# A chunk's late ScalarE work in another order in a Mamba and mixture-of-experts kernel on eight cores

## The chip, the cores and the metric

The kernel runs on all 8 cores of one Trainium2 chip. The time is that of the slowest core in device microseconds, as the median of several runs; before the change it is 1646.54 us (3 runs, 1645.25 to 1647.68).

## The reference, cut to what matters

```python
# x: (1, 4096, 256). Mamba block, then attention and a mixture of 8 experts.
x_ssm, z = split(layernorm(x) @ in_proj_w.T)           # 512 channels each
x_ssm = silu(causal_conv4(x_ssm) + conv_b)
dt, B, C = split(x_ssm @ x_proj_w.T)
delta = softplus(dt @ dt_proj_w.T + dt_proj_b)
def step(h, inp):                                      # over 4096 tokens, 16 states
    dA = exp(delta_t[:, :, None] * A[None, :, :])
    h = dA * h + (delta_t * x_t)[:, :, None] * B_t[:, None, :]
    return h, einsum('bds,bs->bd', h, C_t)
y = (scan(step) + x_ssm * Dp) * silu(z)
out = y @ out_proj_w.T + residual
# then: x1 = x + layernorm(out); src = layernorm(x1); q, k, v from src;
# softmax attention of 16 heads; top-2 experts; two more layer norms
```

## The kernel before

Every core computes the whole Mamba stage; attention and the experts come after it and are split over the cores. The Mamba stage walks 8 chunks of 512 tokens (c), each in 16 units (s), one for each state; a unit has four tiles of 128 channels. For each tile ScalarE writes a decay into one of two PSUM banks (L1010), and VectorE scans with it (L708); once a unit VectorE forms the next unit's input from a broadcast row that TensorE writes into the bank ROW (L670, L1268), GpSimd multiplies the states by C (L563), and TensorE adds them up (L1290). Each engine runs its instructions in program order, and the rest of a chunk's work is put between these tiles: the next chunk's projections and step sizes (front), the block result, sources, keys and values of the chunk before (back), and this chunk's gates. Decay n may start when scan n-2 is done; the banks SIDE and ROW are shared by all the rest, so that a product for one of them waits for the copy of the one before. The gates are z copied out of PSUM in four parts (L952), then one Silu over all of them between two loads of activation tables (L956 to L958).

Of the kernel before, what the change touches and what calls it, by code (L numbers as in the profile page):

```python
# [117 lines left out]
ROW = 6  # L118
SIDE = 7
# [17 lines left out]
def shared(u):  # L137

    return u % NS not in VECTOR_ALONE
# [7 lines left out]
def mamba_stage(nc, a, scr):  # L147
# [3 lines left out]
    with ctx:  # L151
# [262 lines left out]
        def _(pool):  # L414
# [72 lines left out]
            def key_rest(c):  # L487
                pool.wait_ge(k_hi, c + 1)
                nc.gpsimd.tensor_tensor(k_full[:, :, :], k_full[:, :, :], k_parts[:, 0, :, :], ALU.subtract).then_inc(k_rest, 1)
# [37 lines left out]
            for u in range(STATES):  # L527
                c, s = divmod(u, NS)
                front, back = c + 1 < NCH, c > 0
                if s == 2 and c >= 2:  # L530
                    key_last(c - 2)
                if s == 8 and c + 2 < NCH:
                    input_deviations(c + 2)
                if s == 9 and back:
                    inverse_deviation(MO, c - 1)
                if s == 10 and back:
                    add_residual(c - 1)
                if s == 11 and back:
                    inverse_deviation(SRC, c - 1)
                if s == 13 and front:  # L540
                    step_sizes(c + 1, 0)
                if s == 14 and front:
                    scaled_inputs(c + 1, 0)
                if s == 15 and back and front:
                    key_rest(c - 1)
                if s == 14 and not front:
                    pool.wait_ge(weights_in, 16 * (len(loads) + OWN_LOADS))
                    pool.wait_ge(src_out, 16 * (NCH - 1))
                    pool.wait_ge(normal[X0], TT * NCH)
                    pool.wait_ge(normal[XM], TT * NCH)  # L550
                    nc.gpsimd.indirect_dma_start(
                        out=own_src.rearrange("p t d -> p (t d)"), out_offset=None, in_=scr.own_rows(scr.src[0:NCH - 1]),
                        in_offset=bass.IndirectOffsetOnAxis(ap=own_tokens[:, 1:2], axis=0)).then_inc(own_src_in, 16)
                if u + 1 < STATES and shared(u + 1):
                    shared_input(u + 1)

                n = u // C_GROUP
                tiles = CT if u + 1 < STATES else CT // 2
                pool.wait_ge(c_in[n % C_SLOTS], 16 * (n // C_SLOTS + 1))
                pool.wait_ge(scan_done, u * CT + tiles)  # L560
                if u >= 2:
                    pool.wait_ge(y_added, u - 1)
                nc.gpsimd.tensor_tensor(hc[:, u % 2, 0:tiles, :], hs[:, u % 2, 0:tiles, :],  # L563
                                        c_rows[:, n % C_SLOTS, u % C_GROUP:u % C_GROUP + 1, :].broadcast_to((P, tiles, CH)),
                                        ALU.mult).then_inc(hc_ready, 1)
# [281 lines left out]
        def _(act):  # L847
# [99 lines left out]
            def gate_input(c, g, b):  # L947
                if c:

                    act.wait_ge(gated, c)  # L950
                act.wait_ge(z_ps, CT * c + g + 1)
                nc.scalar.activation(zs[:, g, :], bank[:, b, :], ACT.Copy).then_inc(z_ready, 1)  # L952
# [10 lines left out]
            def sources(c, t0=0, t1=TT):  # L963
                if c:
                    act.wait_ge(srcT_ps, KT * c)
                    act.wait_ge(src_out, 16 * c)
                normalise(SRC, c, x1_rows(c), srcc, t0, t1)

            def source_rows(c, k, b):

                act.wait_ge(srcT_ps, KT * c + k + 1)
                nc.scalar.activation(srcT[:, k, :], bank[:, b, :], ACT.Copy).then_inc(srcT_ready, 1)
# [77 lines left out]
            for u in range(STATES):  # L1050
                c, s = divmod(u, NS)
                n = u * CT + 2
                front, back = c + 1 < NCH, c > 0
                ahead = u + 1 < STATES

                decay(n)
                if u:
                    keep_state(u - 1)
                if s == 12 and back:
                    sources(c - 1, 0, 1)  # L1060
                if s == 13:
                    gate_input(c, 2, SIDE)
                if s == 14 and back:
                    source_rows(c - 1, 1, SIDE)

                decay(n + 1)
                if s == 0 and front:
                    feature_rows(c + 1, 0, SIDE)
                if s == 1 and front:
                    conv_input(c + 1, 0, SIDE)  # L1070
                if s == 1 and c >= 2:
                    keys_again(c - 2)
                if s == 2 and front:
                    conv_input(c + 1, 2, SIDE)
                if s == 4 and front:
                    normal_input(c + 1)
                if s == 8 and front:
                    conv_silu(c + 1)
                if s == 9 and c + 2 < NCH:
                    normal_again(c + 2)  # L1080
                if s == 10 and front:
                    b_middle(c + 1)
                if s == 10 and back:
                    block_normal(c - 1)
                if s == 11 and front:
                    step_value(c + 1, 1, SIDE)
                    decayed(c + 1, 0)
                    decayed(c + 1, 1)
                if s == 12 and front:
                    step_value(c + 1, 3, SIDE)  # L1090
                    decayed(c + 1, 2)
                    decayed(c + 1, 3)
                if s == 12:
                    gate_input(c, 0, SIDE)
                if s == 12 and back:
                    sources(c - 1, 1, 2)
                if s == 13 and back:
                    source_rows(c - 1, 0, SIDE)
                if s == 13 and front:
                    softplus(c + 1)  # L1100
                if s == 14:
                    gates(c)
                if s == 15 and back:
                    keys_first(c - 1)

                if ahead:
                    decay(n + 2)
                if s == 12 and back:
                    sources(c - 1, 2, 3)
                if s == 14 and back:  # L1110
                    keys(c - 1, 0, SIDE)
                if s == 15 and back:
                    values(c - 1, 0, SIDE)

                if ahead:
                    decay(n + 3)
                if s == 0 and front:
                    feature_rows(c + 1, 1, ROW)
                if s == 1 and front:
                    conv_input(c + 1, 1, ROW)  # L1120
                if s == 2 and front:
                    conv_input(c + 1, 3, ROW)
                if s in (4, 5, 6, 7) and front:
                    conv_output(c + 1, s - 4)
                if s == 7 and front:
                    keep_halo()
                if s == 9 and front:
                    state_inputs(c + 1)
                if s == 10 and front:
                    step_value(c + 1, 0, ROW)  # L1130
                if s == 11 and front:
                    step_value(c + 1, 2, ROW)
                if s == 12:
                    gate_input(c, 1, ROW)
                if s == 12 and back:
                    sources(c - 1, 3, 4)
                if s == 13:
                    gate_input(c, 3, ROW)
                if s == 14 and back:
                    keys(c - 1, 1, ROW)  # L1140
                if s == 15 and back:
                    values(c - 1, 1, ROW)
# [35 lines left out]
        def _(pe):  # L1178
# [217 lines left out]
            for u in range(STATES):  # L1396
                c, s = divmod(u, NS)
                front, back = c + 1 < NCH, c > 0
# [30 lines left out]
                if s == 12:  # L1429
                    gate_input(c, 0, SIDE)  # L1430
                    gate_input(c, 1, ROW)
                    gate_input(c, 2, SIDE)
                if s == 13 and back:
                    source_rows(c - 1, 0, SIDE)
                if s == 13:
                    gate_input(c, 3, ROW)
                if s == 13 and back:
                    source_rows(c - 1, 1, SIDE)
                if s == 14 and back:
                    keys(c - 1, 0, SIDE)  # L1440
                    keys(c - 1, 1, ROW)
                if s == 15 and back:
# [781 lines left out]
```

## Time and profile before

| what | before |
|---|---|
| median of 3 runs | 1646.54 us |
| the profiled execution, its own time | 1632.14 us |
| its span (slowest core, core 7) | 1630.4 us |
| the other cores' spans | 1620.2 to 1626.9 us |
| granted TensorE clock, mean of a core | 0.866 to 0.871 |
| VectorE busy over the span | 1354.6 us (83%) |
| TensorE busy | 1294.3 us (79%) |
| ScalarE busy | 992.3 us (61%) |
| GpSimd busy | 867.1 us (53%) |
| scans, VectorE L708 | 512 of 1262 ns, 622.2 us |
| Silu of the gates, ScalarE L957 | 8 of 1911 ns, at 151.3 to 1014.0 us |

The Silu of the gates runs once a chunk, so that a chunk takes (1014.0 - 151.3) / 7 = 123.2 us. Busy shares are over the whole span; what the change touches are units 12 to 15 of each chunk and the first three of the next one. "Idle before" in a row is how long the engine stood still ahead of it, with what ended the wait; "issue" means that the profile shows nothing that it waited for.

### The profile page before, as it was taken

Reading aid. Unit: us, or ns where it says so; the run is one execution under the profiler, and the core shown is the slowest. Engines: PE = TensorE matmul, PEld = TensorE weight load, DVE = VectorE, ACT = ScalarE, POOL = GpSimd, SP = SyncE. Lnnn points to the kernel's source line nnn. Section 1 sums busy time; section 2 is a strip of 40 time slices with the busy share of each in tenths; the row PEclk is TensorE's granted clock in tenths of the full one; section 3 lists DMA queues with packets and bytes.
Section 4 is the critical chain, followed back from the end, with each engine's and each line's share of the span. In section 5 each row is a group of like instructions: output and inputs, shape, how many; then the busy total and the mean of one; then the engine's idle time right before and its main releaser. Section 6 shows DMA issues by size and latency. Waiting matters only on the chain. (4 is left out here: it accounts for less than half of the span.)

```text
span 1630.4 us, 23304 instructions; the slowest of 8 cores (1620.2 to 1630.4 us)
## 1 busy us (share of the span) xinstructions
PE 1294.3 (79%) x8574; PEld 521.2 (32%) x8574; DVE 1354.6 (83%) x1727; ACT 992.3 (61%) x1713; POOL 867.1 (53%) x447
## 2 busy tenths in 40 slices
PE   7666767758777777776776646879999999998997
PEld 4211322322322322332322212513333333325665
DVE  6998998998998998998998999578898898861213
ACT  6566567667667667667667546407677777774220
POOL 3777788887888887888887888340000000000001
PEclk9776787986896996896996767959999999999998
DMA  4132323343242332342331333399212111100000
GB/s 126 51 73 42 82 67 75 68 101 80 65 111 68 77 110 67 78 110 67 78 97 67 85 98 91 110 209 257 53 36 40 40 20 40 20 1 1 0 0 13
DMA packets 58242, 117.11 MB, mean 72 GB/s; under 512 B 6776, under 2 KB 30720, under 8 KB 56592
## 3 DMA queue, kind: packets, MB, share of 16 engines
q1 hardware_dynamic: 57120, 113.33, 28.0%
q0 software_dynamic: 432, 1.57, 0.3%
q8 instruction: 68, 1.11, 0.3%
q10 hardware_dynamic: 576, 0.72, 0.2%
q14 instruction: 46, 0.38, 0.1%
HBM read 94.89 MB, written 20.71 MB: 71 GB/s over the span
## 5 line engine op out<-in xcount | busy, mean ns | idle before, releaser
L708 DVE TENSOR_TENSOR_SCAN mamba_hs<-m_bank,mamba_carry,mamba_dBx 128x512 f32<-128x512 f32 x512 | 622.2, 1262 | 30.6 <-issue 22.5
L563 POOL TENSOR_TENSOR mamba_hc<-mamba_hs,mamba_c_rows 128x2048 f32<-128x2048 f32 x128 | 589.0, 4602 | 73.3 <-DVE mamba_hs L708 44.4
L1010 ACT ACTIVATE m_bank<-mamba_delta,mamba_small 128x512 f32<-128x512 f32 x512 | 352.6, 689 | 293.2 <-DVE mamba_hs L708 289.4
L1687 ACT ACTIVATE attention_probs<-attention_bank 128x512 f32<-128x512 f32 x512 | 267.6, 601 | 134.5 <-PE attention_bank L1776 134.4
L670 DVE TENSOR_TENSOR mamba_dBx<-m_bank,mamba_dx 128x1536 f32<-128x1536 f32 (+1 forms) x127 | 245.2, 1930 | 21.2 <-PE m_bank L1268 21.2
L1290 PE MATMUL m_bank<-mamba_hc,mamba_ident 32*32 32x512 f32 x4096 | 176.4, 720 | 93.0 <-POOL mamba_hc L563 92.5
L1785 PE MATMUL attention_bank<-attention_kst,attention_qst 96*128 96x512 bf16 x512 | 205.0, 404 | 15.6 <-DMA attention_qst<-q_scratch 13.7
L1647 POOL COPY attention_vh<-attention_vtok 128x512 f32<-128x512 f32 x16 | 9.8, 613 | 353.0 <-PE attention_bank L1799 344.3
L1776 PE MATMUL attention_bank<-attention_qst,attention_kst 99*128 99x512 bf16 x512 | 193.3, 386 | 3.4 <-ACT attention_probs L1687 3.0
L1716 DVE TENSOR_REDUCE attention_mx<-attention_bank 128x1 f32<-128x512 f32 x256 | 160.1, 682 | 20.6 <-PE attention_bank L1785 20.6
L1716 DVE TENSOR_REDUCE attention_mx_early<-attention_bank 128x1 f32<-128x512 f32 x256 | 163.1, 683 | 14.4 <-PE attention_bank L1785 10.8
L1799 PE MATMUL attention_bank<-attention_probs,attention_vh 128*32 128x512 f32 x1024 | 137.1, 608 | 0.7 <-ACT attention_probs L1687 0.7
L1215 PE MATMUL m_bank<-mamba_xs,mamba_conv_diag 128*128 128x512 f32 x232 | 114.9, 641 | 21.3 <-ACT mamba_xc L886 18.1
L524 POOL TENSOR_TENSOR mamba_dBx<-mamba_b_rows,mamba_dx 128x512 f32<-128x512 f32 x80 | 101.6, 1270 | 37.1 <-DMA mamba_b_rows<-rows_scratch 36.7
L1241 PE MATMUL m_bank<-mamba_xp,mamba_w_dt 16*128 16x512 f32 x64 | 56.2, 1027 | 57.6 <-DVE mamba_dBx L670 57.6
L1776 PEld LDWEIGHTS attention_bank<-attention_qst,attention_kst 99*128 99x128 bf16 x512 | 50.5, 100 | 155.3 <-ACT attention_probs L1687 113.9
L1306 PE MATMUL m_bank<-mamba_xmT,mamba_w_in 128*128 128x512 f32 x128 | 80.7, 787 | 23.0 <-DVE mamba_dBx L670 14.9
L1290 PEld LDWEIGHTS m_bank<-mamba_hc,mamba_ident 32*32 32x32 f32 x4096 | 32.1, 111 | 183.0 <-POOL mamba_hc L563 127.7
L1268 PE MATMUL m_bank<-mamba_b_parts,mamba_select 96*128 96x512 bf16 x128 | 57.1, 446 | 39.4 <-DVE mamba_dBx L691 10.5
L1204 PE MATMUL m_bank<-mamba_xmT,mamba_w_in 128*128 128x512 f32 x128 | 67.9, 660 | 12.9 <-DVE mamba_dBx L670 12.7
L1785 PEld LDWEIGHTS attention_bank<-attention_kst,attention_qst 96*128 96x128 bf16 x512 | 50.3, 99 | 80.5 <-DVE attention_mx_early L1716 20.4
L2058 DVE SCALAR_TENSOR_TENSOR experts_acc<-experts_bank,experts_weights,experts_acc 128x256 f32<-128x256 f32 x32 | 14.0, 478 | 69.8 <-PE experts_bank L2095 69.7
(231 smaller groups left out, 1575.2 us busy)
## 6 DMA issues: line engine op xcount, KB each, us to landing
mamba_c_rows<-rows_scratch SPq DMA_DIRECT2D x64, 512.0 KB, 5.1
mamba_b_rows<-rows_scratch SPq DMA_DIRECT2D x80, 256.0 KB, 6.5
k_scratch<-mamba_k_parts SPq DMA_DIRECT2D x48, 128.0 KB, 6.2
attention_kst<-k_scratch SPq DMA_DIRECT2D x16, 384.0 KB, 4.9
src_scratch<-mamba_srcc SPq DMA_DIRECT2D x8, 512.0 KB, 2.6
attention_kst<-k_scratch SPq DMA_DIRECT2D x16, 256.0 KB, 5.4
attention_vtok<-v_scratch SPq DMA_DIRECT2D x1, 4096.0 KB, 22.2
own_w<-in_W SPq DMA_DIRECT2D x2, 2048.0 KB
```

The source lines that it names most:

```text
L524: nc.gpsimd.tensor_tensor(dBx[:, u % 2, LAST, :], b_rows[:, n % B_SLOTS, :], dx[:, c % 2, LAST, :], ALU.mult).then_inc(dBx_shared, 1)
L563: nc.gpsimd.tensor_tensor(hc[:, u % 2, 0:tiles, :], hs[:, u % 2, 0:tiles, :], c_rows[:, n % C_SLOTS, u % C_GROUP:u % C_GROUP + 1, :].broad ...
L670: nc.vector.tensor_tensor(dBx[:, u % 2, 0:tiles, :], bank[:, ROW:ROW + 1, :].broadcast_to((P, tiles, CH)), dx[:, c % 2, 0:tiles, :], ALU.m ...
L708: nc.vector.tensor_tensor_scan(hs[:, u % 2, ct, :], bank[:, DA_BANKS[n % 2], :], dBx[:, u % 2, ct, :], carry[:, u % NS, ct:ct + 1], ALU.mu ...
L1010: nc.scalar.activation(bank[:, DA_BANKS[n % 2], :], delta[:, c % 2, ct, :], ACT.Exp, scale=a_neg[:, ct, s:s + 1]).then_inc(dA_ready, 1)
L1215: last = nc.tensor.matmul(bank[:, b, :], conv_diag[:, j, k, :], xs[:, j, k:k + CH], start=k == 0, stop=k == TAPS - 1)
L1290: last = nc.tensor.matmul(bank[QUAD * j:QUAD * (j + 1), g, :], ident[rows, rows], hc[rows, u % 2, j, :], start=False, stop=True, skip_grou ...
L1687: nc.scalar.activation(probs[:, n // 2 % NP, n % 2, :], bank[:, SCORES + n % RING, :], ACT.Exp, scale=float(HD) ** -0.5).then_inc(exp_done, 1)
L1716: nc.vector.reduce_max(dst[:, n:n + 1], bank[:, MAXES + n % RING, :], X).then_inc(max_done, 1)
L1776: nc.tensor.matmul(bank[:, SCORES + n % RING, :], kst[0:KR + SPLITS, k0:k0 + P], qst[0:KR + SPLITS, b * CH:(b + 1) * CH], start=True, stop ...
L1785: nc.tensor.matmul(bank[:, MAXES + n % RING, :], qst[0:KR, q0:q0 + P], kst[0:KR, k0:k0 + CH], start=True, stop=True).then_inc(max_scored, 1)
L1799: last = nc.tensor.matmul(bank[VW * g:VW * (g + 1), OUT, :], vh[:, b % 2, 4 * v + g, :], probs[:, (2 * v + g // 2) % NP, g % 2, :], start= ...
```

## The change

ScalarE's pieces keep their form and are moved between decays. In unit 12 the copy of gate part 0 comes after the third decay that the unit issues (it came before it), and sources 1 with it; in unit 13 come sources 2 and 3, then part 2, and source row 0 after the fourth decay. The third part's product moves on TensorE from unit 12 to 13, behind the next unit's row. The Silu of the gates moves from unit 14 to 15. The keys' first rounding moves from unit 15 to unit 0 of the next chunk (except in the last chunk), their second one from unit 1 to 2; on GpSimd key_rest moves from unit 15 to 1 and key_last from unit 2 to 3.

```diff
@@ -527,7 +527,9 @@
             for u in range(STATES):
                 c, s = divmod(u, NS)
                 front, back = c + 1 < NCH, c > 0
-                if s == 2 and c >= 2:
+                if s == 1 and c >= 2:
+                    key_rest(c - 2)
+                if s == 3 and c >= 2:
                     key_last(c - 2)
                 if s == 8 and c + 2 < NCH:
                     input_deviations(c + 2)
@@ -541,8 +543,6 @@
                     step_sizes(c + 1, 0)
                 if s == 14 and front:
                     scaled_inputs(c + 1, 0)
-                if s == 15 and back and front:
-                    key_rest(c - 1)
                 if s == 14 and not front:
                     pool.wait_ge(weights_in, 16 * (len(loads) + OWN_LOADS))
                     pool.wait_ge(src_out, 16 * (NCH - 1))
@@ -1058,17 +1058,15 @@
                     keep_state(u - 1)
                 if s == 12 and back:
                     sources(c - 1, 0, 1)
-                if s == 13:
-                    gate_input(c, 2, SIDE)
-                if s == 14 and back:
-                    source_rows(c - 1, 1, SIDE)
+                if s == 13 and back:
+                    sources(c - 1, 2, 3)
 
                 decay(n + 1)
                 if s == 0 and front:
                     feature_rows(c + 1, 0, SIDE)
                 if s == 1 and front:
                     conv_input(c + 1, 0, SIDE)
-                if s == 1 and c >= 2:
+                if s == 2 and c >= 2:
                     keys_again(c - 2)
                 if s == 2 and front:
                     conv_input(c + 1, 2, SIDE)
@@ -1090,23 +1088,27 @@
                     step_value(c + 1, 3, SIDE)
                     decayed(c + 1, 2)
                     decayed(c + 1, 3)
-                if s == 12:
-                    gate_input(c, 0, SIDE)
-                if s == 12 and back:
-                    sources(c - 1, 1, 2)
                 if s == 13 and back:
-                    source_rows(c - 1, 0, SIDE)
+                    sources(c - 1, 3, 4)
+                if s == 13:
+                    gate_input(c, 2, SIDE)
                 if s == 13 and front:
                     softplus(c + 1)
-                if s == 14:
+                if s == 14 and back:
+                    source_rows(c - 1, 1, SIDE)
+                if s == 15:
                     gates(c)
-                if s == 15 and back:
+                if s == 15 and back and not front:
                     keys_first(c - 1)
+                if s == 0 and c >= 2:
+                    keys_first(c - 2)
 
                 if ahead:
                     decay(n + 2)
                 if s == 12 and back:
-                    sources(c - 1, 2, 3)
+                    sources(c - 1, 1, 2)
+                if s == 12:
+                    gate_input(c, 0, SIDE)
                 if s == 14 and back:
                     keys(c - 1, 0, SIDE)
                 if s == 15 and back:
@@ -1132,10 +1134,10 @@
                     step_value(c + 1, 2, ROW)
                 if s == 12:
                     gate_input(c, 1, ROW)
-                if s == 12 and back:
-                    sources(c - 1, 3, 4)
                 if s == 13:
                     gate_input(c, 3, ROW)
+                if s == 13 and back:
+                    source_rows(c - 1, 0, SIDE)
                 if s == 14 and back:
                     keys(c - 1, 1, ROW)
                 if s == 15 and back:
@@ -1429,14 +1431,13 @@
                 if s == 12:
                     gate_input(c, 0, SIDE)
                     gate_input(c, 1, ROW)
+                if s == 13:
                     gate_input(c, 2, SIDE)
+                    gate_input(c, 3, ROW)
                 if s == 13 and back:
                     source_rows(c - 1, 0, SIDE)
-                if s == 13:
-                    gate_input(c, 3, ROW)
-                if s == 13 and back:
+                if s == 14 and back:
                     source_rows(c - 1, 1, SIDE)
-                if s == 14 and back:
                     keys(c - 1, 0, SIDE)
                     keys(c - 1, 1, ROW)
                 if s == 15 and back:
```

## Rows read from the trace of the kernel before

**Rows 1.** Timeline of VectorE in chunk 4: start us, us, line, operation, count, idle before.

```profile
638.54 2.46 DVE L708 TENSOR_TENSOR_SCAN mamba_hs<-m_bank,mamba_carry,mamba_dBx 128x512 f32<-128x512 f32 x2 [2.71 <-issue]
642.46 2.29 DVE L670 TENSOR_TENSOR mamba_dBx<-m_bank,mamba_dx 128x2048 f32<-128x2048 f32 x1 [1.46 <-PE m_bank L1268]
...
656.66 2.48 DVE L708 TENSOR_TENSOR_SCAN mamba_hs<-m_bank,mamba_carry,mamba_dBx 128x512 f32<-128x512 f32 x2 [0.40 <-issue]
```

**Rows 2.** Timelines of TensorE and then ScalarE in the same units of chunk 4.

```profile
632.94 8.09 PE L1306 MATMUL m_bank<-mamba_xmT,mamba_w_in 128*128 128x512 f32 x12 [1.26 <-ACT mamba_delta L928]
...
651.36 1.28 ACT L956 ACT_TABLE_LOAD   x1
652.65 1.91 ACT L957 ACTIVATE mamba_zs<-mamba_zs 128x2048 f32<-128x2048 f32 x1
```

**Rows 3.** Timelines of ScalarE and then TensorE at the Mamba stage's end.

```profile
1022.09 1.06 ACT L997 ACTIVATE mamba_xn<-m_bank 128x512 f32<-128x512 f32 x2
...
1023.50 1.06 PE L1453 MATMUL m_bank<-mamba_ident,mamba_xin 128*128 128x128 f32 x8
```

## The prediction

> VectorE bounds the Mamba stage: it scans almost without a break, and loses time mainly in the late units of a chunk. In chunk 4 it stands still for 2.71 us ahead of unit 13's first scan, 1.46 us ahead of the input formed from the next row, and 0.40 us behind the Silu [rows 1].
>
> The first wait comes from ScalarE's order: the copy of gate part 0, which needs its product, stands ahead of a decay that could already be written. Behind that decay it holds up only the next one; I put the wait that is left at 0.9 us. The row's wait shrinks too: a third of the 8.09 us of gate products, or 2.7 us at their mean, goes behind the row [rows 2]. Against scans that now come earlier, that row still costs about 1.2 us. By the start of unit 15's input VectorE is then about 2.0 us ahead.
>
> Most of this is given back. The Silu with its two table loads keeps ScalarE for 1.28 + 1.91 + 1.28 = 4.5 us [rows 2]. In unit 14 VectorE had an extra multiply of 1.2 us to cover it and still waited 0.40 us; in unit 15 it has none, so the wait becomes about 1.4 us. I reckon a net gain of 0.7 us a chunk, 5 us over seven chunks. The keys' roundings go into idle time of ScalarE and GpSimd and cost nothing.
>
> The last chunk loses. There the values' copies end ScalarE's queue, and TensorE's own-source products and the last state sum wait for them [rows 3]. With 4.5 us of Silu ahead, the stage's end comes about 4 us later, less 2 us of removed waits. The sum is 5 - 2 = 3 us less.
>
> The strongest way to the other side: part 2 now stands ahead of the softplus, and if TensorE does its product at the low clock, scans of unit 14 wait 2 us in each chunk; the time would be about 1653 us.
>
> I predict 1643.6 us, with a range of 1637.5 to 1649.5 us; chances: faster by over 0.2% 0.44, within 0.2% 0.40, slower 0.16.

## The result, and the profile after

The change makes the kernel slower.

| what | before | after |
|---|---|---|
| median of the runs | 1645.89 us (4 runs, 1629.62 to 1647.68) | 1658.05 us (4 runs, 1655.18 to 1658.84) |
| ratio, after to before | | 1.0084 (95% interval 1.0049 to 1.012) |
| the profiled execution, its own time | 1632.14 us | 1655.18 us |
| its span | 1630.4 us | 1653.5 us |
| spans of the cores | 1620.2 to 1630.4 us | 1628.3 to 1653.5 us |
| first gate product (L621), mean of the 8 cores | 169.5 us | 170.9 us |
| seventh gate product | 912.9 us | 919.7 us |
| last gate product (L798) | 1021.3 us | 1031.4 us |
| attention's first product (L1785; L1786 after) | 1064.4 us | 1074.8 us |

The four last rows are starts (on VectorE, the last one on TensorE), one for each core and then the mean. A gate product is VectorE's multiplication of a chunk's sum by its gates; it comes early in the next chunk. The rows split the loss: 1.4 us up to the first gate product, (919.7 - 912.9) - 1.4 = 5.4 us in the next six chunks, (1031.4 - 1021.3) - 6.8 = 3.3 us between the seventh and the last one, and 0.3 us up to attention; 10.4 us in sum. The spread of runs includes executions in which the cores of one die ran slower; the ratios, here and below, leave these out. The head of the page after, its busy times (share of the span, instructions) and the slices of the granted clock:

```profile
span 1653.5 us, 23304 instructions; the slowest of 8 cores (1628.3 to 1653.5 us)
...
PE 1321.2 (80%) x8574; PEld 526.2 (32%) x8574; DVE 1361.7 (82%) x1727; ACT 995.0 (60%) x1713; POOL 865.5 (52%) x447
...
PEclk9876887776787987997997658858899999999998
```

The same stretch of chunk 4 as in [rows 1], VectorE's timeline after (start us, us, line, operation, count, idle before):

```profile
638.93 1.28 DVE L708 TENSOR_TENSOR_SCAN mamba_hs<-m_bank,mamba_carry,mamba_dBx 128x512 f32<-128x512 f32 x1 [1.07 <-ACT m_bank L1010]
641.04 2.29 DVE L670 TENSOR_TENSOR mamba_dBx<-m_bank,mamba_dx 128x2048 f32<-128x2048 f32 x1 [0.82 <-PE m_bank L1270]
...
645.61 2.29 DVE L652 TENSOR_TENSOR mamba_delta<-mamba_delta,mamba_soft 128x1024 f32<-128x1024 f32 x1
...
658.39 2.29 DVE L670 TENSOR_TENSOR mamba_dBx<-m_bank,mamba_dx 128x2048 f32<-128x2048 f32 x1
...
664.37 2.46 DVE L708 TENSOR_TENSOR_SCAN mamba_hs<-m_bank,mamba_carry,mamba_dBx 128x512 f32<-128x512 f32 x2 [1.33 <-issue]
```

The wait of 2.71 us ahead of unit 13's first scan is gone and 1.07 us is left, one scan later; the wait for the row is 0.82 instead of 1.46 us; and the scans behind the Silu, now the first ones of the next chunk, wait 1.33 us, not 0.40. VectorE's addition to the step sizes (L652) now takes 2.29 us. Before, it stood like this beside GpSimd's addition to the other half; VectorE's timeline, then GpSimd's:

```profile
647.03 1.20 DVE L652 TENSOR_TENSOR mamba_delta<-mamba_delta,mamba_soft 128x1024 f32<-128x1024 f32 x1
```

```profile
644.51 2.35 POOL L479 TENSOR_TENSOR mamba_delta<-mamba_delta,mamba_soft 128x1024 f32<-128x1024 f32 x1 [4.04 <-ACT mamba_soft L945]
647.25 5.39 POOL L563 TENSOR_TENSOR mamba_hc<-mamba_hs,mamba_c_rows 128x2048 f32<-128x2048 f32 x1 [0.38 <-issue]
```

And GpSimd's timeline after:

```profile
644.43 2.38 POOL L479 TENSOR_TENSOR mamba_delta<-mamba_delta,mamba_soft 128x1024 f32<-128x1024 f32 x1 [3.08 <-ACT mamba_soft L945]
646.77 5.50 POOL L563 TENSOR_TENSOR mamba_hc<-mamba_hs,mamba_c_rows 128x2048 f32<-128x2048 f32 x1
```

Before, VectorE came to its addition at 647.03, when GpSimd's had ended (644.51 + 2.35 = 646.86). After, it comes at 645.61, GpSimd's addition holds it until 646.81, and it ends at 647.90: 1.1 us of the head start are lost. GpSimd's addition starts no earlier than before (644.43 against 644.51), as it waits for ScalarE's logarithms (L945).

This holds in every chunk. Per chunk, as the mean of chunks 1 to 6 and of the 8 cores, from one chunk's first L670 to the next one's:

| VectorE, us per chunk | before | after |
|---|---|---|
| length of the chunk | 123.91 | 124.80 |
| idle | 6.60 | 6.43 |
| the addition L652 | 1.37 | 2.32 |

VectorE's idle time even falls by 0.17 us; the chunk gets longer by 0.89 us, and the addition by 0.95 us. A blocked instruction shows as busy and not as a wait. In this trace six cores (all but 4 and 5) also had a granted clock of 0.81 for parts of the time from 111 to 443 us; before, none had. Chunks 4 to 6, which come later, give the same: 1.03 us longer, idle 0.03 us less, the addition 0.93 us more. On cores 4 and 5 attention starts 7.5 us later than before, and not 10.4 us, so some of the mean may be that clock's.

The end of the Mamba stage after, in the timelines of ScalarE, TensorE and VectorE ([rows 3] are before):

```profile
1021.44 1.28 ACT L956 ACT_TABLE_LOAD   x1
1022.73 1.91 ACT L957 ACTIVATE mamba_zs<-mamba_zs 128x2048 f32<-128x2048 f32 x1
1024.66 1.28 ACT L958 ACT_TABLE_LOAD   x1
1025.96 1.06 ACT L987 ACTIVATE mamba_k_parts<-mamba_x1c 128x1024 bf16<-128x1024 f32 x1
1026.92 1.07 ACT L997 ACTIVATE mamba_xn<-m_bank 128x512 f32<-128x512 f32 x2
```

```profile
1023.45 1.14 PE L1292 MATMUL m_bank<-mamba_hc,mamba_ident 32*32 32x512 f32 x32
1028.24 1.94 PE L1454 MATMUL m_bank<-mamba_ident,mamba_xin 128*128 128x128 f32 x8 [3.65 <-ACT mamba_xn L997]
1030.11 2.01 PE L1292 MATMUL m_bank<-mamba_hc,mamba_ident 32*32 32x512 f32 x32
```

```profile
1023.18 3.25 DVE L789 TENSOR_TENSOR mamba_hc<-mamba_hs,mamba_c_rows 128x1024 f32<-128x1024 f32 x1
1032.31 2.36 DVE L798 TENSOR_TENSOR mamba_soft<-m_bank,mamba_zs 128x1024 f32<-128x1024 f32 x2 [5.88 <-PE m_bank L1292]
```

Before, VectorE on the same core:

```profile
1018.00 4.84 DVE L708 TENSOR_TENSOR_SCAN mamba_hs<-m_bank,mamba_carry,mamba_dBx 128x512 f32<-128x512 f32 x4 [1.09 <-issue]
1022.98 2.02 DVE L789 TENSOR_TENSOR mamba_hc<-mamba_hs,mamba_c_rows 128x1024 f32<-128x1024 f32 x1
1026.38 2.36 DVE L798 TENSOR_TENSOR mamba_soft<-m_bank,mamba_zs 128x1024 f32<-128x1024 f32 x2 [1.38 <-PE m_bank L1290]
```

VectorE's wait ahead of the last gate product grows from 1.38 to 5.88 us. The values' copies (L997) start at 1026.92 instead of 1022.09, since 4.5 us of table loads and Silu stand ahead of them. TensorE, which needs those copies, stops for 3.65 us, and then works at half the clock: its own-source products take 1.94 us (1.06 before) and the state sum 2.01 us (1.15 before). On seven cores the clock is at 0.50 there, behind stops of 3.1 to 3.7 us; on core 2 it stays at 1.00 through a stop of 3.75 us. TensorE's timeline and VectorE's wait (us in total, times, longest) on core 2 after:

```profile
1026.94 1.06 PE L1454 MATMUL m_bank<-mamba_ident,mamba_xin 128*128 128x128 f32 x8 [3.75 <-ACT mamba_xn L997]
1027.94 1.14 PE L1292 MATMUL m_bank<-mamba_hc,mamba_ident 32*32 32x512 f32 x32
```

```profile
DVE mamba_soft L798 <- PE m_bank L1292: 4.2, 1, 4.2
```

So of the 4.5 us that the wait grows by, about 2.8 us are the later copies and 1.7 us the clock.

GpSimd's last two products in the same stretch, before and then after:

```profile
1017.05 6.87 POOL L563 TENSOR_TENSOR mamba_hc<-mamba_hs,mamba_c_rows 128x2048 f32<-128x2048 f32 x2 [1.97 <-issue]
```

```profile
1018.49 6.86 POOL L563 TENSOR_TENSOR mamba_hc<-mamba_hs,mamba_c_rows 128x2048 f32<-128x2048 f32 x2 [0.97 <-issue]
```

VectorE's own product (L789) ends 1.1 us after them in both: 1025.00 after 1023.92, and 1026.43 after 1025.35. Here too it came early, and took 3.25 instead of 2.02 us.

Last, the attention stage. In the profiled run two cores ran it at a lower granted clock; windows of core 7, then of core 4 (length, busy time of TensorE, its weight loads, VectorE, ScalarE and GpSimd with counts, granted clock, DMA share, GB/s):

```profile
1150.00:1160.00 10.00, 10.00 (x52) 2.87 (x52) 7.72 (x18) 6.27 (x12) 0.00 (x0) 0.81 0.01 2
1200.00:1210.00 10.00, 10.00 (x49) 2.80 (x48) 7.57 (x14) 6.33 (x12) 0.00 (x0) 0.81 0.18 72
1220.00:1230.00 10.00, 10.00 (x60) 3.66 (x58) 8.34 (x17) 7.14 (x15) 0.63 (x1) 1.00 0.39 79
```

```profile
1150.00:1160.00 10.00, 10.00 (x60) 3.66 (x58) 8.32 (x16) 6.96 (x15) 0.00 (x0) 1.00 0.39 78
```

From its first product to its last, attention took core 7 399.4 us (383.7 before), and core 4 382.2 us. Core 7 ended last in all four runs. That doesn't mean that the lower clock is in the ratio: three of the four runs before lie at 1645.25 to 1647.68 us, about 15 us above the medians of the kernel before on the two chips below (1630.7 and 1631.97 us), and no clock of their cores is on record. Against these three the kernel after takes 1658.05 - 1646.54 = 11.5 us more; against the fourth, 1629.62 us, it would be 28 us.

### The profile page after: what moved, and what is told of

It is laid out like the page before. It is cut to its first block and busy times, and to the rows that moved or that the text cites. A ratio compares the mean times of both kernels' runs of the same rounds, so it can differ in the third digit from the quotient of the medians.

```text
span 1653.5 us, 23304 instructions; the slowest of 8 cores (1628.3 to 1653.5 us)
## 1 busy us (share of the span) xinstructions
PE 1321.2 (80%) x8574; PEld 526.2 (32%) x8574; DVE 1361.7 (82%) x1727; ACT 995.0 (60%) x1713; POOL 865.5 (52%) x447
## 3 DMA queue, kind: packets, MB, share of 16 engines
q0 software_dynamic: 432, 1.57, 0.3%
## 5 line engine op out<-in xcount | busy, mean ns | idle before, releaser
L670 DVE TENSOR_TENSOR mamba_dBx<-m_bank,mamba_dx 128x1536 f32<-128x1536 f32 (+1 forms) x127 | 245.3, 1931 | 21.1 <-PE m_bank L1270 20.9
L1292 PE MATMUL m_bank<-mamba_hc,mamba_ident 32*32 32x512 f32 x4096 | 180.9, 739 | 92.4 <-POOL mamba_hc L563 92.1
L1786 PE MATMUL attention_bank<-attention_kst,attention_qst 96*128 96x512 bf16 x512 | 211.4, 416 | 14.1 <-DMA attention_qst<-q_scratch 12.2
L1777 PE MATMUL attention_bank<-attention_qst,attention_kst 99*128 99x512 bf16 x512 | 199.5, 398 | 3.3 <-ACT attention_probs L1688 3.0
L1800 PE MATMUL attention_bank<-attention_probs,attention_vh 128*32 128x512 f32 x1024 | 142.5, 630 | 0.7 <-ACT attention_probs L1688 0.7
L524 POOL TENSOR_TENSOR mamba_dBx<-mamba_b_rows,mamba_dx 128x512 f32<-128x512 f32 x80 | 101.7, 1272 | 26.1 <-DMA mamba_b_rows<-rows_scratch 25.9
L1786 PEld LDWEIGHTS attention_bank<-attention_kst,attention_qst 96*128 96x128 bf16 x512 | 51.3, 100 | 80.7 <-issue 23.8
```

The costliest lines, as they stand in the source:

```text
L524: nc.gpsimd.tensor_tensor(dBx[:, u % 2, LAST, :], b_rows[:, n % B_SLOTS, :], dx[:, c % 2, LAST, :], ALU.mult).then_inc(dBx_shared, 1)
L670: nc.vector.tensor_tensor(dBx[:, u % 2, 0:tiles, :], bank[:, ROW:ROW + 1, :].broadcast_to((P, tiles, CH)), dx[:, c % 2, 0:tiles, :], ALU.m ...
L1292: last = nc.tensor.matmul(bank[QUAD * j:QUAD * (j + 1), g, :], ident[rows, rows], hc[rows, u % 2, j, :], start=False, stop=True, skip_grou ...
L1777: nc.tensor.matmul(bank[:, SCORES + n % RING, :], kst[0:KR + SPLITS, k0:k0 + P], qst[0:KR + SPLITS, b * CH:(b + 1) * CH], start=True, stop ...
L1786: nc.tensor.matmul(bank[:, MAXES + n % RING, :], qst[0:KR, q0:q0 + P], kst[0:KR, k0:k0 + CH], start=True, stop=True).then_inc(max_scored, 1)
L1800: last = nc.tensor.matmul(bank[VW * g:VW * (g + 1), OUT, :], vh[:, b % 2, 4 * v + g, :], probs[:, (2 * v + g // 2) % NP, g % 2, :], start= ...
```

## The experiments

The first four kernels ran side by side on one chip, the other three on another. Ratios are to the kernel before on the same chip (median 1630.7 us on the first, 1631.97 us on the second). "Start of attention" is the mean over the 8 cores of one profiled execution; it was 1064.4 us before and 1074.8 us after.

### 1. The gates' Silu back in unit 14 everywhere

```diff
                     source_rows(c - 1, 1, SIDE)
-                if s == 15:
+                if s == 14:
                     gates(c)
```

> The kernel after, with the Silu of the gates put back into unit 14 in every chunk; all else as changed. Theory (the Silu in unit 15 is the main cause): VectorE's wait of 1.3 us ahead of each next chunk's first scans goes, and so does the wait of 5.9 us ahead of the last gate product; the Mamba stage ends about 10 us earlier than in the kernel after, and the time is within 3 us of the kernel before. Rival (the loss is the lower granted clock of some cores in the attention stage, which the order in the Mamba stage doesn't touch): the time stays 10 us or more above the kernel before, with a stretch of clock 0.81 behind 1100 us on two cores.

Measured: attention started at 1067.5 us, 7.3 us earlier than after, where 10 us were expected. Its four runs lay between 1632.19 and 1733.23 us, too far apart for a ratio; the shortest is 1.5 us above the median before. In the profiled one (1654.1 us) cores 2 and 3 had a granted clock of 0.81 from 1518 us to the end, in the experts' stage, so that this clock also comes with the Silu at its old place. The waits of core 2 from 1010 to 1045 us (us in total, times, longest):

```profile
DVE mamba_soft L798 <- PE m_bank L1292: 1.4, 1, 1.4
```

The wait ahead of the last gate product is that of before. So 7.3 of the 10.4 us hang on where the Silu stands; by this row of starts alone, for want of a ratio. From the input of unit 15 to the first one formed in the next chunk (chunks 1 to 6, all cores) VectorE takes 15.96 us here and 16.71 us after: 0.75 us a chunk for the Silu's place (0.66 us in chunks 4 to 6).

### 2. The Silu back in unit 14 in the last chunk alone

```diff
-                if s == 15:
+                if s == (15 if front else 14):
                     gates(c)
```

> The kernel after, with the Silu of the gates put back into unit 14 in the last chunk only. Theory: only the end of the Mamba stage changes; the wait ahead of the last gate product falls from 5.9 to about 1.4 us, the stage ends 3 to 4 us earlier than in the kernel after, the other chunks are as there, and about 10 us of the loss stays. Rival (the longer pause of TensorE at the stage's end is what lowers the clock of the attention stage): the clock of 0.81 on two cores goes as well, and the time falls by 16 us or more.

Measured: 1638.61 us, ratio 1.0046 (1.0034 to 1.0059); attention started at 1070.4 us. VectorE's timeline in core 0:

```profile
1021.29 4.85 DVE L708 TENSOR_TENSOR_SCAN mamba_hs<-m_bank,mamba_carry,mamba_dBx 128x512 f32<-128x512 f32 x4 [2.01 <-issue]
...
1030.83 2.36 DVE L798 TENSOR_TENSOR mamba_soft<-m_bank,mamba_zs 128x1024 f32<-128x1024 f32 x2 [1.38 <-PE m_bank L1292]
```

The wait ahead of the gate product falls back to 1.38 us, at the price of 2.01 us that unit 15's scans then wait behind the Silu: about 4.5 us less there and 2.0 us more here, 2.5 us in sum. The start of attention is 1074.8 - 1070.4 = 4.4 us earlier, but not all of this is the Silu's: about 2 us of it are there at the seventh gate product already (917.7 us, 919.7 after), and up to there the two kernels are the same program. From the seventh gate product to attention the cores take 152.7 us here, 155.1 us after and 156.2 us in the repeated run of the kernel after, so the last chunk's Silu is worth 2.3 to 3.5 us. As the same program differs by 2 us between two runs at the seventh gate product, no single start of attention is better than that.

No core shows the clock of 0.81, and the time is 1638.61 us; but the unchanged kernel after has none in its attention stage either when it is repeated, at 1644.23 us (experiment 7), so this says nothing for the rival.

### 3. The gates' copies, the sources and the third product alone

The kernel before with the whole change but for four things: the Silu's place, the keys' first rounding, their second one, and GpSimd's two key pieces. The lines (cut), with the two places that stay:

```diff
+                if s == 13 and back:
+                    sources(c - 1, 2, 3)
...
+                if s == 13:
+                    gate_input(c, 2, SIDE)
...
+                if s == 12:
+                    gate_input(c, 0, SIDE)
...
                 if s == 14:
                     gates(c)
...
                 if s == 15 and back:
                     keys_first(c - 1)
```

> The kernel after, with the Silu of the gates in unit 14 and the keys' two roundings and GpSimd's two key steps back where they were; what is left of the change is the later copies of gate parts 0 and 2, the sources and the later product. Theory: without key_last in unit 3 GpSimd's product of that unit starts 4.2 us behind the unit's input again instead of 5.7 us, the key stores and the B rows behind them go out 1.5 us earlier, and VectorE's waits in units 6 to 8 shrink by 0.7 us a chunk: 4 us less than with the Silu alone put back, and 2 to 6 us under the kernel before. Rival (the keys' roundings lie in idle time and cost nothing, as predicted): equal to the run with the Silu alone put back, within 1 us.

Measured: 1628.33 us, ratio 0.9982 (0.997 to 0.9994); attention started at 1061.4 us, 3.0 us earlier than before. VectorE's timeline in chunk 4, core 7:

```profile
629.34 1.28 DVE L708 TENSOR_TENSOR_SCAN mamba_hs<-m_bank,mamba_carry,mamba_dBx 128x512 f32<-128x512 f32 x1 [0.91 <-ACT m_bank L1010]
631.10 2.29 DVE L670 TENSOR_TENSOR mamba_dBx<-m_bank,mamba_dx 128x2048 f32<-128x2048 f32 x1 [0.48 <-PE m_bank L1268]
...
635.68 2.29 DVE L652 TENSOR_TENSOR mamba_delta<-mamba_delta,mamba_soft 128x1024 f32<-128x1024 f32 x1
...
646.90 2.49 DVE L708 TENSOR_TENSOR_SCAN mamba_hs<-m_bank,mamba_carry,mamba_dBx 128x512 f32<-128x512 f32 x2 [0.90 <-issue]
```

This part of the change is a gain: the waits fall as in the kernel after. It is a small one, as L652 takes 2.29 us here too and the wait behind the Silu doubles to 0.90 us with the Silu at its old place: who comes early waits for the same thing. Against the run with the Silu alone put back attention starts 6.1 us earlier, so the rival of equal times falls. The theory's first step holds (GpSimd's product of unit 3 starts 4.3 us behind the input, 5.7 after; chunks 2 to 7), and from the input of unit 6 to that of unit 9 VectorE takes about 0.6 us a chunk less.

### 4. VectorE's blocked addition one scan later

```diff
                 scan(n)
+                if s == 14 and front:
+                    last_inputs_delta(c + 1)
...
-                if s == 13 and front:
-                    last_inputs_delta(c + 1)
```

> The kernel after, with VectorE's half of the step sizes' addition one scan later, behind the first scan of unit 14. Theory (VectorE and GpSimd slow each other down when their additions run at the same time): the addition takes 1.2 us again instead of 2.3 us, and the kernel is 5 to 7 us faster than the kernel after. Rival (VectorE only got ahead into a wait that comes anyway, so that a shorter addition is lost to the next wait): the addition takes 1.2 us, but each chunk is as long as before, within 0.3 us.

Measured: 1664.79 us, ratio 1.0208 (1.0176 to 1.024); attention started at 1097.6 us. VectorE and then GpSimd, chunk 4, core 5:

```profile
660.79 5.18 DVE L652 TENSOR_TENSOR mamba_delta<-mamba_delta,mamba_soft 128x1024 f32<-128x1024 f32 x1
```

```profile
660.39 4.50 POOL L563 TENSOR_TENSOR mamba_hc<-mamba_hs,mamba_c_rows 128x2048 f32<-128x2048 f32 x1
```

Both fell, the theory that a later addition would be a free one, and the rival that each chunk would stay as long. That it is blocked shows here even more plainly: it ends at 665.97, 1.1 us after GpSimd's product has ended (664.89), just as it ended 1.1 us after GpSimd's addition in the kernel after. But it came 0.4 us behind a product of 4.50 us instead of 1.2 us behind an addition of 2.38 us, and so it took 5.18 us. It is so in every chunk of every core (5.16 to 5.20 us, where the kernel after has 2.21 to 2.56), and the interval around it, from the input of unit 14 to that of unit 15, grows from 9.20 to 12.44 us.

### 5. The keys' chain alone

The kernel before, with the keys' roundings and GpSimd's two key pieces moved.

```diff
-                if s == 2 and c >= 2:
+                if s == 1 and c >= 2:
+                    key_rest(c - 2)
+                if s == 3 and c >= 2:
                     key_last(c - 2)
...
-                if s == 15 and back and front:
-                    key_rest(c - 1)
...
-                if s == 1 and c >= 2:
+                if s == 2 and c >= 2:
                     keys_again(c - 2)
...
-                if s == 15 and back:
+                if s == 15 and back and not front:
                     keys_first(c - 1)
+                if s == 0 and c >= 2:
+                    keys_first(c - 2)
```

> The kernel before, with only the keys' chain moved as the change moves it: first rounding in unit 0, key_rest in unit 1, second rounding in unit 2, key_last in unit 3. Theory (key_last in unit 3 holds up GpSimd's product, and behind it the queue's C rows, key stores and B rows): the product of unit 3 starts about 5.7 us behind the unit's input instead of 4.2 us, the waits in units 6 to 8 grow by about 0.7 us a chunk, and the kernel is 3 to 6 us slower than before. Rival (the keys' roundings lie in idle time, and the 6 us between the two runs with and without them came from the state of the chip): within 1 us of the kernel before.

Measured: 1636.39 us, ratio 1.0022 (1.0007 to 1.0038); attention started at 1066.4 us, 2.0 us later than before. GpSimd's timeline at the start of chunk 4 (core 5), where L493 is key_last:

```profile
565.55 2.16 POOL L493 TENSOR_TENSOR mamba_k_parts<-mamba_x1c,mamba_k_parts 128x1024 bf16<-128x1024 f32 x1
567.66 1.28 POOL L524 TENSOR_TENSOR mamba_dBx<-mamba_b_rows,mamba_dx 128x512 f32<-128x512 f32 x1
568.88 4.54 POOL L563 TENSOR_TENSOR mamba_hc<-mamba_hs,mamba_c_rows 128x2048 f32<-128x2048 f32 x1
...
582.03 1.27 POOL L524 TENSOR_TENSOR mamba_dBx<-mamba_b_rows,mamba_dx 128x512 f32<-128x512 f32 x1 [2.90 <-DMA mamba_b_rows<-rows_scratch]
```

The keys aren't free. In unit 3 GpSimd now has 2.16 us of key work ahead of its share of the next input (L524), and its product of that unit starts 5.7 us behind the input instead of 4.5 us (chunks 2 to 7), much as expected. But VectorE's waits in units 5 to 8 grow by 0.13 us a chunk, not by 0.7 us; the interval from the input of unit 13 to that of unit 14 grows by about 0.2 us too, and why it does isn't shown.

### 6. The keys' stores three units later

```diff
-                if s == 4 and c >= 2:
+                if s == 7 and c >= 2:
                     store_k(c - 2)
```

> The kernel after, with the six key stores of a chunk issued three units later, behind the B rows of units 5 to 8 in the queue. Theory (the B rows stand behind the key stores in one queue): the intervals between the inputs of units 6 to 9 fall to their least, 6.4 us each, in nearly all chunks, the Mamba stage ends 4 to 7 us earlier than in the kernel after, and the times of the cores lie closer together. Rival (GpSimd's later product itself makes VectorE wait there, through the scan that waits for it): the intervals stay as in the kernel after.

This tried whether the later keys hold up the queue of the broadcast rows of B. Measured: 1640.93 us, ratio 1.005 (1.0032 to 1.0067), against 1.0064 for the unchanged kernel after beside it. GpSimd's timeline in core 2:

```profile
334.20 1.28 POOL L524 TENSOR_TENSOR mamba_dBx<-mamba_b_rows,mamba_dx 128x512 f32<-128x512 f32 x1 [4.46 <-DMA mamba_b_rows<-rows_scratch]
```

A wait for the rows is still there, and from the input of unit 5 to that of unit 9 VectorE takes 26.16 us as after (26.17; 25.94 before; chunks 1 to 6, all cores). Attention started at 1073.6 us, 1.2 us earlier than after, where 4 to 7 us were expected. So the stores' place isn't the reason for the intervals; what makes the keys cost 2 us stays open.

### 7. The kernel after once more

> The kernel after once more, unchanged, beside the kernel before on the same chip. Theory (the loss is made in the Mamba stage on every core): the last gate product comes about 10 us later than in the kernel before on the mean of the cores, and the ratio lies between 1.005 and 1.008, also where no core shows the clock of 0.81 behind 1100 us. Rival (the lowered clock of the attention stage belongs to the change): two cores show 0.81 there again in nearly every run, and the ratio is 1.012 or more.

Measured: 1644.23 us, ratio 1.0064 (1.0042 to 1.0085); attention started at 1075.7 us, 11.3 us later than before. Core 3's waits from 1010 to 1045 us, and two windows of its attention stage:

```profile
DVE mamba_soft L798 <- PE m_bank L1292: 6.8, 1, 6.8
```

```profile
1150.00:1160.00 10.00, 10.00 (x58) 3.12 (x59) 9.09 (x21) 7.28 (x14) 0.00 (x0) 1.00 0.06 17
1200.00:1210.00 10.00, 10.00 (x62) 2.85 (x60) 9.39 (x21) 7.29 (x15) 0.00 (x0) 1.00 0.01 2
```

The loss up to attention is nearly the same on another chip, and no core of this trace shows 0.81 in attention, so the rival falls. In the Mamba stage cores 2 and 3 have it for parts of the time from 225 to 367 us; on the other six attention starts 8.8 us later than before. The change costs about 0.6%, 10 to 12 us, with no help from the attention stage.

## Why the prediction was wrong

The forecast was 3 us less, with a range of 1637.5 to 1649.5 us. The kernel took 1658.05 us, 0.84% more than before, and 0.64% more in a second set of runs on another chip. Attention, the stage behind the Mamba stage, started 10.4 us later (1074.8 us against 1064.4, mean of the 8 cores), so that most of the loss is made in the Mamba stage. Some of these 10.4 us may be a lower granted clock: on the two cores that never had 0.81 it started 7.5 us later, and on the six such cores of the second chip's run 8.8 us.

**The main cause of the longer time is the new place of the gates' Silu.** With the Silu alone put back into unit 14, attention started 7.3 us earlier: 4.4 us of it up to the seventh chunk's gate product and 2.9 us behind it. The keys' steps cost 2.0 us when they were moved alone. With the keys' steps put back as well, so that only the later copies, sources and product were left, it started another 6.1 us earlier, and the kernel was faster than before (ratio 0.9982, 0.997 to 0.9994). Such starts are of one execution each, and the same program differs by 2 us between two of them.

**The step of the forecast that failed most is another one: the 2.0 us that VectorE was to be ahead in each chunk.** The Silu's price was about right in the inner chunks. The forecast had 2.0 us won and 1.0 us given back behind the Silu (it then counted 0.7 and not 1.0 as the rest). Measured, as the mean of chunks 1 to 6 and all cores, were 0.6 us won, 1.3 us given back and 0.25 us lost in the other units: 0.9 us lost a chunk. The missing 1.4 us of head start are about 10 us over seven chunks, of the 13 us between the forecast and the start of attention. The steps one by one:

1. **The copy of gate part 0 behind a decay leaves 0.9 us of a wait of 2.71 us.** Right in chunk 4: 1.07 us was left. From the input of unit 13 to that of unit 14 VectorE takes 10.75 us before and 8.47 us after in this chunk, 2.3 us less. But the mean of chunks 1 to 6 and all cores is 10.06 and 8.49 us, 1.57 us less: the forecast took a chunk with long waits for all of them.

2. **VectorE is 2.0 us ahead by the start of unit 15's input.** This step failed: of the 1.57 us VectorE lost 0.97 us again up to the input of unit 15 (8.23 us before, 9.20 after), so that 0.6 us were left. In between stands its addition to the next chunk's step sizes (L652), which stood in no term of the sum. VectorE reached it 1.4 us sooner in chunk 4, while GpSimd was still at its own addition of the same kind, and it took 2.29 instead of 1.20 us; over all chunks and cores the median went from 1.38 to 2.29 us. GpSimd's addition waits for ScalarE and started no earlier. Both read two operands in SBUF. VectorE's wait turned into a longer instruction: in a chunk its idle time fell by 0.17 us and this addition grew by 0.95 us. That GpSimd blocks it is confirmed by the kernel in which the addition came one scan later: there it met GpSimd's product of 4.50 us right after its start and took 5.18 us in each chunk, and the kernel took 2.1% more than before. In each case it ended 1.1 us after GpSimd's instruction, as VectorE's last product of states and C does too. The Trainium skill, page "SBUF — State Buffer", section "Who interferes with whom", says that a VectorE instruction with two SBUF inputs and a GpSimd instruction that reads SBUF share a pair of ports as an exclusive lock, and that the later one blocks fully. By that rule, the trace agrees: 2.29 and 5.18 us, each the rest of GpSimd's instruction and then about 1.1 us. What the kernel would win with an addition that meets nothing wasn't run.

3. **Behind the Silu in unit 15 the scans wait 1.4 us, 1.0 more than before.** About right: 1.33 us in chunk 4. From the input of unit 15 to the first one formed in the next chunk VectorE takes 16.71 us instead of 15.45 (chunks 1 to 6), 1.3 us more. Not all of it is the new place: with the Silu back in unit 14 the same stretch takes 15.96 us, as a VectorE that comes early waits longer behind the Silu there too. So the new place costs 0.75 us a chunk against the old one (0.66 us in chunks 4 to 6).

4. **The keys' roundings go into idle time and cost nothing.** Wrong. Moved alone they cost 2.0 us at the start of attention and 0.22% (0.07 to 0.38%) of the time. GpSimd has 2.16 us of key work in unit 3, where it also owes VectorE a part of the next input. Storing the keys three units later changed nothing in units 5 to 9 (26.16 and 26.17 us), so the place of these stores isn't the way; the way is open.

5. **The last chunk's end comes 4 us later, less 2 us of removed waits.** Too low: from the seventh to the last gate product the cores took 111.6 us instead of 108.3 (3.3 us more, where the forecast had 2), and 112.4 us on the other chip. The chain was the foreseen one, on core 7: table load at 1021.44, Silu, table load, the keys' rounding at 1025.96, the values' copies at 1026.92 instead of 1022.09. What the sum lacked is TensorE's clock. TensorE had nothing to do for 3.65 us while it waited for these copies, its granted clock then was 0.5 of full (1.2 GHz), and the two products ahead of the last gate product took 1.94 and 2.01 us instead of 1.06 and 1.15. VectorE waited 5.88 us there instead of 1.38, 4.5 us more; on core 2, where the clock stayed at 1.00 through a stop of 3.75 us, it waited 4.2 us, so the clock's part is 1.7 us. Of the removed waits, 0.89 and 1.09 us are really gone, but VectorE then came early to its product with C and was held by GpSimd's: 3.25 us instead of 2.02. On this core 4.5 - 2.0 + 1.2 = 3.7 us are left. With the Silu back in unit 14 in the last chunk alone the ratio to before was 1.0046, against 1.0064 to 1.0084 with all of the change, and the stretch from the seventh gate product to attention was 2.3 to 3.5 us shorter.

6. **The strongest other side: part 2's copy ahead of the softplus makes the scans of unit 14 wait.** It would have given 1653 us, and the time came out near it by luck: after part 2's copy, VectorE shows no wait in chunk 4 from the input formed in unit 13 (641.04 us) to the first scans of the next chunk (664.37 us).

Two things stay open: how the keys cost 2 us when moved alone, and why their share looks larger beside the rest. The parts don't add up exactly: the kernel with only the copies moved starts attention at 1061.4 us, and with copies and keys at 1067.5, which would give the keys 6.1 us. Starts of single cores differ by several us from run to run, and the parts may also meet each other.

That the first ratio, 1.0084, is above the second, 1.0064, isn't explained; the two intervals overlap. In the first set's profiled run two cores ran attention at a granted clock of 0.81 from about 1109 to 1219 us, and core 7 took 399.4 us for it instead of 383.7, while core 4 of the same die ran at 1.00 and took 382.2 us. In the second chip's run of the same kernel no core had 0.81 there. But three of the first set's four runs of the kernel before are about 15 us longer than that kernel is on the other chips, and the fourth isn't; against those three the kernel after takes 11.5 us more, as in the second set. So the 0.81 may well have slowed both kernels there, and it isn't shown to be in the ratio.

## What to carry to other kernels

When a change lets VectorE arrive earlier, read what GpSimd runs at the new time: here two instructions that both read two SBUF operands didn't overlap, and 0.97 of 1.57 us of head start went into a longer instruction, where no view of waits shows it. Price an instruction that goes late in a stage by what follows it in its own queue at the stage's end, not by the average chunk: the new place of 4.5 us of loads and Silu cost about 0.7 us in an inner chunk and 2.3 to 3.5 us in the last one. Read what a change can win in all chunks and not in one (2.3 us in chunk 4, 1.57 us in the mean). And a change of several parts can hold a gain (0.18% here) under the loss of another part, so run the parts alone.

## What the runs showed of the hardware

- VectorE's addition of 128x1024 takes 1.20 us alone, 2.29 us when GpSimd's addition is halfway, 5.18 us when it comes 0.4 us behind the start of GpSimd's product of 4.50 us. The block goes the other way too: GpSimd's product that ran beside or right behind VectorE's addition took 5.39 us before and 5.50 us after, instead of 4.50 us.
- TensorE's clock was 1.00 in the 4 us from 1023 us, and 0.50 from 1028 to 1032, after a stop of 3.65 us, on core 7. On seven cores it was at 0.50 behind stops of 3.1 to 3.7 us; on core 2 it stayed at 1.00 after a stop of 3.75 us, and the two products took 1.06 and 1.14 us. The two windows of core 7 after (length, busy time of TensorE, its weight loads, VectorE, ScalarE and GpSimd with counts, granted clock, DMA share, GB/s):

```profile
1023.00:1027.00 4.00, 1.58 (x35) 0.34 (x33) 3.29 (x2) 3.97 (x4) 2.35 (x2) 1.00 0.00 0
1028.00:1032.00 4.00, 3.76 (x40) 1.84 (x40) 0.00 (x0) 2.14 (x3) 1.38 (x2) 0.50 0.32 131
```

- Cores 6 and 7 ran attention at a granted clock of 0.81 for about 110 us, while cores 4 and 5 of that die had 1.00. With the Silu put back, cores 2 and 3 had 0.81 from 1518 us to the end, and core 0 of their die 1.00. The Trainium skill, page "TensorE: Matmul & The Clock Gate", Part 1, tells of a peak-current limiter that takes the whole die to 13/16 of the clock. The value agrees (13/16 = 0.81); that the whole die is taken does not, as these traces have two cores of it at 0.81 and others at 1.00 in the same window.
